# Causal mask of a quad-head attention moved from VectorE and GpSimd onto TensorE

### What does this kernel compute?

```python
# 2048 tokens, 128 channels, 16 heads, 8 channels per head
q = concat([q_c, rope(q_e)]); k = concat([k_c, rope(k_e)])
scores = einsum('bhqd,bhkd->bhqk', q, k) / sqrt(8)
causal = tril(ones((t, t), bool))
scores = where(causal, scores, -inf)
att = softmax(scores, axis=-1)
y = einsum('bhqk,bhkd->bhqd', att, v)
x = x + y.reshape(b, t, c) @ Wc
```

### What was edited?

The mask becomes a second matmul that accumulates into the same PSUM columns. In the first pass each diagonal chunk gets `cmaskT` transposed times the identity over its last 128 columns; in the second pass each diagonal block gets the identity times `cmaskT` over its first 128 columns. Both are 128 x 128 x 128 in bf16. The masked maximum on VectorE becomes the plain reduction, the GpSimd step CAUSAL and its semaphore go, the values wait for the exponential itself, and the mask tile `maskw` with its making goes.

```diff
@@ -121,7 +121,6 @@
             mx0 = sb("mx0", [P, 2, GT, 4, GROUPS], F32, s)
             mxm0 = sb("mxm0", [P, 2, GT, 4], F32, s)
             rden0 = sb("rden0", [P, 2, GT, 4], F32, s)
-            maskw = sb("maskw", [P, GW], F32, s)
         sb("region_a0w", [P, 8 * P])
         wc_hi = sb("wc_hi", [P, C], F32R)
         wc_lo = sb("wc_lo", [P, C], F32R)
...
@@ -271,8 +270,6 @@
         y1t_ps = sem("y1t_ps")
 
         mask_step = sem("mask_step")
-        maskw_done = sem("maskw_done")
-        causal_done = sem("causal_done")
         qm_done = sem("qm_done")
         bm_done = sem("bm_done")
         raw_done = sem("raw_done")
...
@@ -1073,8 +1070,6 @@
                         at = s_at(before[g] + 4 * min(kt, 4 * g) + sum((4, 3, 2, 1)[:max(kt - 4 * g, 0)]))
                         add(at, "S", g, kt, 0)
                         add(at + 0.48 * min(4, 4 * g + 4 - kt), "S", g, kt, 1)
-                        if kt >= 4 * g:
-                            add(at + 0.49 * min(4, 4 * g + 4 - kt), "CAUSAL", g, kt)
                         if kt == 1 and g:
                             add(at + 1.51, "TO", g - 1)
                             if quad == QUADS - 1:
...
@@ -1092,7 +1087,6 @@
                 for g in range(GROUPS):
                     add(before_at(before[3] + 16 * (g + 1)) + (2 if g < 3 else 0.1), "VQ", g)
                     add(before_at(before[3] + 16 * (g + 1)) + 2 if g < 3 else m_at(before[3]) + 1, "KS", g)
-            steps.append((0.5, 0, "MW"))
             steps = sorted(steps, key=lambda s: s[0])
 
             placed, users = [], []
...
@@ -1147,10 +1141,7 @@
         def a0_pe_values(pe, quad, g, kt):
 
             jd, u = a0_jd(g, kt), a0_unit(g, kt)
-            if kt >= 4 * g:
-                pe.wait_ge(causal_done, 16 * quad + kt + 1)
-            else:
-                pe.wait_ge(exp0_done, SS * quad + 4 * u + 4 + CREDIT)
+            pe.wait_ge(exp0_done, SS * quad + 4 * u + 4 + CREDIT)
             if kt == 4 * g:
                 pe.wait_ge(vq_done, 4 * quad + g + 1)
             if kt == 0:
...
@@ -1175,7 +1166,11 @@
                     pe.wait_ge(qm_done, 8 * quad + 2 * g + 2)
                     pe.wait_ge(tqk_done, 8 * quad + 2 * g + 2)
                 o = ps[:, bank, 0:k1 - k0]
-                nc.tensor.matmul(o, qT_m[:, g % 2, hd, t * P:(t + 1) * P], kT_m[:, k0:k1], start=True, stop=True).then_inc(mx_ps, 1)
+                diag = k1 == (g * GT + t + 1) * P
+                last = nc.tensor.matmul(o, qT_m[:, g % 2, hd, t * P:(t + 1) * P], kT_m[:, k0:k1], start=True, stop=not diag)
+                if diag:
+                    last = nc.tensor.matmul(o[:, k1 - k0 - P:], cmaskT[:], identb[:], start=False, stop=True)
+                last.then_inc(mx_ps, 1)
             elif kind == "TB":
                 g, = args
                 pe.wait_ge(nm_done, 4 * quad + g + 1)
...
@@ -1193,7 +1188,11 @@
                     i = 4 * u + hd
                     keys, queries = kT_s[:, kt * P:(kt + 1) * P], qT_b[g % 2][hd]
                     pe.wait_ge(exp0_done, SS * quad + (i - 2 if i > 2 else 0) + CREDIT)
-                    nc.tensor.matmul(ps[:, 4 + i % 3, jd * P:], keys, queries[:, jd * P:], start=True, stop=True).then_inc(s0_ps, 1)
+                    diag = kt >= 4 * g
+                    last = nc.tensor.matmul(ps[:, 4 + i % 3, jd * P:], keys, queries[:, jd * P:], start=True, stop=not diag)
+                    if diag:
+                        last = nc.tensor.matmul(ps[:, 4 + i % 3, jd * P:(jd + 1) * P], identb[:], cmaskT[:], start=False, stop=True)
+                    last.then_inc(s0_ps, 1)
                 if half and kt:
                     a0_pe_values(pe, quad, g, kt - 1)
                 elif half and g:
...
@@ -1295,18 +1294,10 @@
                 route0_act(act, f0b_r)
 
         def a0_dve_step(dve, quad, kind, args, bank, before_it):
-            first = quad == 0
             if kind == "MX":
                 g, t, hd, c, k0, k1, item = args
                 dve.wait_ge(mx_ps, MXS * quad + item + 1)
-                w = k1 - k0
-                if k1 == (g * GT + t + 1) * P:
-                    if first and item == 0:
-                        dve.wait_ge(maskw_done, 2)
-                    nc.vector.tensor_tensor_reduce(out=ps[:, bank, 0:w], in0=ps[:, bank, 0:w], in1=maskw[:, GW - w:], scale=1.0, scalar=NEG, op0=ALU.add, op1=ALU.max,
-                                                   accum_out=mx0[:, g % 2, t, hd, c:c + 1]).then_inc(mx_done, 1)
-                else:
-                    nc.vector.tensor_reduce(out=mx0[:, g % 2, t, hd, c:c + 1], in_=ps[:, bank, 0:w], axis=AX.X, op=ALU.max).then_inc(mx_done, 1)
+                nc.vector.tensor_reduce(out=mx0[:, g % 2, t, hd, c:c + 1], in_=ps[:, bank, 0:k1 - k0], axis=AX.X, op=ALU.max).then_inc(mx_done, 1)
             elif kind == "MC":
                 g, = args
                 dve.wait_ge(mx_done, MXS * quad + 8 * (g + 1) * (g + 2) + MX_CREDIT)
...
@@ -1356,19 +1347,6 @@
                 wait_apart(pool, stack_step, 16 * quad + 4 * g + 4 + 4, pool_turn)
                 for o, src, at, half in ((qs, q, 2, 0), (ks, k, 1, 0)):
                     nc.gpsimd.tensor_tensor(o[:, :, :, at * DH:(at + 1) * DH], src, o[:, :, :, 0:DH], ALU.subtract).then_inc(stack_done, 1)
-            elif kind == "MW":
-                pool.wait_ge(pj_step, 2 * GROUPS)
-                nc.gpsimd.memset(maskw[:], 0.0).then_inc(maskw_done, 1)
-                pool.wait_ge(maskw_done, 1)
-                nc.gpsimd.affine_select(out=maskw[:, GW - P:], in_=maskw[:, GW - P:], compare_op=ALU.is_ge, fill=NEG, base=0,
-                                        pattern=[[-1, P]], channel_multiplier=1).then_inc(maskw_done, 1)
-            elif kind == "CAUSAL":
-                g, kt = args
-                jd, u = a0_jd(g, kt), a0_unit(g, kt)
-                pool.wait_ge(exp0_done, SS * quad + 4 * u + 4 + CREDIT)
-                diagonal = prob[:, (u % 2) * 4:(u % 2) * 4 + 4, jd * P:(jd + 1) * P]
-                nc.gpsimd.affine_select(out=diagonal, in_=diagonal, compare_op=ALU.is_ge, fill=0.0, base=0,
-                                        pattern=[[0, 4], [1, P]], channel_multiplier=-1).then_inc(causal_done, 1)
             elif kind == "MASK":
                 of, g, pair = args
                 loaded, moved, src = (tqk_done, qm_done, qn_a[:]) if of == "TQ" else (tb_done, bm_done, qn_b[:])
```

### What did one profiled run look like?

The page is one execution under the profiler, slowest core; times in us unless marked ns, Lnnn a source line. Parts: engine busy times, 40 slices in busy tenths (PEclk is TensorE's granted clock), DMA queues, the critical chain, the costliest instruction groups (busy, mean ns, idle before and its releaser), DMA issues.

```text
span 1588.1 us, 22827 instructions
## 1 busy us (share of the span) xinstructions
PE 1429.9 (90%) x7100; PEld 1016.9 (64%) x7100; DVE 1148.6 (72%) x2685; ACT 956.1 (60%) x1645; POOL 412.8 (26%) x536
## 2 busy tenths in 40 slices
PE   4899995999999999999989999788897799879887
PEld 3677784555555555555467777566675688757666
DVE  5567776987777777776247778877878677777765
ACT  3578882156767667667768888545543455445454
POOL 6100002343153252231000005644442000034444
PEclk9999998799999999999989999989998899999999
DMA  6211110000000000000013111222221000022222
GB/s 176 55 41 41 40 41 0 1 1 1 1 1 1 1 1 1 1 1 1 1 40 135 41 40 54 81 81 77 84 102 52 28 20 13 28 80 87 101 80 80
DMA packets 23935, 67.87 MB, mean 43 GB/s; under 512 B 2592, under 2 KB 13088, under 8 KB 19552
## 3 DMA queue, kind: packets, MB, share of 16 engines
q1 hardware_dynamic: 23120, 66.67, 12.0%
q10 hardware_dynamic: 720, 0.04, 0.0%
HBM read 65.26 MB, written 1.44 MB: 42 GB/s over the span
## 4 chain that ended last, share of the span: by engine, by line
PE 65%; DVE 18%; ACT 7%; issue 7%; POOL 2%; DVEq 0%; DMA 0%; ACTq 0%; POOLq 0%
PE ps L460 12%; PE ps L461 11%; PE ps L462 11%; PE ps L1178 9%; PE ps L1196 8%; PE ps L1159 8%; DVE hs L939 3%; ACT hs_hi L883 2%; DVE xn L436 1%; DVE hs_lo L915 1%; PE ps L1589 1%; DVE nt L422 1%; ACT prob L1281 1%; DVE ps L1306 1%; PE ps L536 1%
## 5 line engine op out<-in xcount | busy, mean ns | idle before, releaser
L1281 ACT ACTIVATE prob<-ps 128x512 f32<-128x512 f32 (+3 forms) x640 | 299.7, 539 | 130.9 <-PE ps L1196 128.3
L1309 DVE TENSOR_REDUCE mx<-ps 128x1 f32<-128x384 f32 (+2 forms) x384 | 220.1, 602 | 64.2 <-PE ps L1178 63.6
L1178 PE MATMUL ps<-kT_m,qT_m 128*128 128x512 f32 (+3 forms) x640 | 219.4, 423 | 6.0 <-DVE mx L1306 2.2
L727 ACT ACTIVATE h<-ps,b1T 128x512 f32<-128x512 f32 x256 | 165.8, 682 | 75.0 <-PE ps L462 66.4
L1178 PEld LDWEIGHTS ps<-kT_m,qT_m 128*128 128x128 f32 x640 | 116.2, 197 | 127.8 <-DVE mx L1309 58.6
L738 DVE TENSOR_TENSOR h_lo<-h,h_hi 128x1024 fp32r<-128x1024 f32 x128 | 158.5, 1240 | 46.7 <-ACT h_hi L732 46.5
L915 DVE TENSOR_TENSOR hs_lo<-hs,hs_hi 128x512 fp32r<-128x512 f32 x136 | 122.5, 901 | 87.0 <-ACT hs_hi L883 86.3
L1306 DVE CUSTOM_DVE_ANT_0 ps<-ps,maskw 128x512 f32<-128x512 f32 (+3 forms) x256 | 156.0, 625 | 36.4 <-PE ps L1178 36.0
L837 POOL TENSOR_TENSOR sgw<-sg,cwb1a 128x512 f32<-128x512 f32 x64 | 87.6, 1372 | 301.4 <-ACT sg L901 299.5
L1159 PE MATMUL ps<-prob,vq 128*32 128x512 f32 (+3 forms) x1280 | 150.1, 541 | 1.4 <-POOL prob L1370 1.1
L883 ACT ACTIVATE hs_hi<-hs 128x512 fp32r<-128x512 f32 x136 | 85.7, 630 | 100.6 <-DVE hs L939 94.5
(11 more groups left out here) (232 smaller groups left out, 2937.7 us busy)
## 6 DMA issues: line engine op xcount, KB each, us to landing
cwb<-cwd SPq DMA_DIRECT2D x32, 512.0 KB, 3.6
cwb1a<-cwd SPq DMA_DIRECT2D x16, 1024.0 KB, 4.6
cwb1b<-cwd SPq DMA_DIRECT2D x16, 1024.0 KB, 4.6
wraw<-in_W SPq DMA_DIRECT2D x16, 256.0 KB, 3.4
m1raw<-in_m SPq DMA_DIRECT2D x1, 3264.0 KB, 11.9
tabq<-in_rope SPq DMA_DIRECT2D x8, 256.0 KB, 3.2
tabk<-in_rope SPq DMA_DIRECT2D x4, 512.0 KB, 4.2
a0raw<-in_a0down SPq DMA_DIRECT2D x1, 1536.0 KB, 13.4
```

The source lines that it names most:

```text
L727: nc.scalar.activation(h[:, c, :], ps[:, c, :], ACT.Gelu, bias=b1T[:, e * CH + c:e * CH + c + 1]).then_inc(h_done, 1)
L1178: nc.tensor.matmul(o, qT_m[:, g % 2, hd, t * P:(t + 1) * P], kT_m[:, k0:k1], start=True, stop=True).then_inc(mx_ps, 1)
L1281: nc.scalar.activation(prob[:, (u % 2) * 4 + hd, jd * P:], ps[:, 4 + i % 3, jd * P:], ACT.Exp, scale=SCALE0).then_inc(exp0_done, 1)
L1309: nc.vector.tensor_reduce(out=mx0[:, g % 2, t, hd, c:c + 1], in_=ps[:, bank, 0:w], axis=AX.X, op=ALU.max).then_inc(mx_done, 1)
```

### What were the times without the change?

| what | value |
|---|---|
| median of 3 runs | 1587.04 us (1586.62 to 1589.78) |
| profiled execution: its time, its span | 1589.78 us, 1588.1 us |
| TensorE (PE) busy, matmuls | 1429.9 us (90%), 7100 |
| VectorE (DVE) busy | 1148.6 us (72%) |
| ScalarE (ACT) busy | 956.1 us (60%) |
| GpSimd (POOL) busy | 412.8 us (26%) |
| chain that ended last | PE 65%, DVE 18%, ACT 7%, issue 7%, POOL 2% |

### What did the forecast say?

The prediction took TensorE to bound the attention stage. Masks 56 us, less 6 for the zeroing, 4 for the maxima and 13 absorbed in gaps, gave +33 us, 1620 us, between 1598 and 1642.

### Did it help?

New time over old: 1.016, so slower.

The changed kernel takes 1613.26 us (median of 4 runs, 1611.98 to 1617.17) against 1588.41 us before: 24.9 us or 1.6% more, ratio 1.016, 95% interval 1.0134 to 1.0184. The profiled execution has a span of 1610.1 us.

What follows compares the result with a forecast made beforehand.

Steps and rivals of the forecast that it cites:

- TensorE as the limit: Attention stage, 520 to 570 us: TensorE busy 49.67 of 50 us, against 38.03 for VectorE and 34.51 for ScalarE.
- The price of a mask: Both attention passes: 512 added 128-column matmuls at 0.11 us each, partly the next matmul's weight load, 56 us of TensorE work.
- What the pauses absorb: Attention chain: of 18 us for ScalarE and issue, largely gaps where TensorE waits on the diagonal, 13 us absorbed.
- What the removed work gives: Attention chain: GpSimd's zeroing goes, 5.6 us, and 4 of 9 us for VectorE's maxima are won.
- The other side: Attention: masked maxima hold TensorE up 31.5 us, masks cost 28 us, gaps absorb 15: 1563 us; chance of faster 0.1.

### Why was the prediction right, and which of its terms were not?

The forecast was 1620 us, slower than before, with 1598 to 1642 as the range; the kernel took 1613.3 us. The direction, the reason and the range held: TensorE bounds this attention, the 512 mask matmuls go onto it, and what leaves VectorE and GpSimd hardly counts. Its +33 us came out as +24.9 us. Of its terms the price of the masks had its size; what the pauses absorb was twice as large as forecast, and what the removed work gives about half.

**The main cause.** The 512 mask matmuls stand on the engine that sets the pace. With all of them left out and everything else of the change kept, the kernel took 1583.5 us and a quad of four heads in the middle 120.9 us; with them 1613.3 us and 129.5 us. 128 masks per quad cost 8.6 us, 0.067 us each. Over the whole attention that is 31.3 us (521.7 to 553.0 us).

The matmuls of that quad, read from the recorded end of one to the end of the next, divide its length. Work is the sum of the steps as they usually are for their columns and for the matmul ahead (0.23 us for 512 columns, for one); pauses are what single steps have above that:

| middle quad, us | length | TensorE's work | its pauses |
|---|---|---|---|
| before | 121.7 | 113.1 | 8.0 |
| the change without its masks | 120.9 | 113.1 | 7.3 |
| the change in the first pass alone | 125.9 | 120.7 | 4.6 |
| the change in the second pass alone | 124.6 | 119.6 | 4.4 |
| the change | 129.5 | 127.2 | 1.5 |
| the change with every mask twice | 135.7 | 134.3 | 0.6 |

**TensorE as the limit: right, but not by the busy time.** The prediction read 49.67 us busy in 50. A middle quad before shows TensorE busy 120.01 of 121.67 us, and yet it had 8 us of pauses. The recorded matmuls contain their drain and overlap, so they cover pauses in which nothing new is issued. The Trainium skill, "Perfetto Trace Analysis", in the note at its head, calls matmul busy time a bad metric because matmuls are pipelined. This trace agrees: the quad without masks was recorded as 99.0% busy, and 14 us more of TensorE's work made it only 8.6 us longer.

**The price of a mask: right on the average, and in part by luck.** The prediction took 0.11 us each, 56 us, from 128-column matmuls that follow each other with float32 weights of their own, partly the mask and partly the next full matmul's weight load. The work of a quad grew by 14.1 us for 128 masks, 0.11 us each; at that price 512 are 57 us. But no mask has this price, it is the mean of two. Here are three pieces of the first pass after, of 512 columns without a mask ahead of it, its mask, and 512 columns behind that mask:

```profile
496.45 0.23 PE ps L1170
496.68 0.07 PE ps L1172
496.75 0.29 PE ps L1170
```

That is 0.07 + 0.06 = 0.13 us, and so it is for 90 of the 128 masks of a quad. The other 38 cost little more than their own 0.07 us: 15 stand ahead of the values' matmuls and 7 ahead of transposes, which hardly get longer by it, and 16 stand behind a score of 128 columns, where the next matmul was just as much longer before the change. The kernel before shows that without any mask: two scores of 128 columns (0.06 and 0.11 us), then a matmul of 512 columns in the first pass (L1178), which takes 0.29 us instead of 0.23:

```profile
578.99 0.37 PE ps L1178
579.36 0.17 PE ps L1196 x2
579.53 0.29 PE ps L1178
```

So it isn't the change from bf16 to float32 that makes the full matmul longer, but the short one ahead of it. Cutting the mask from 128 columns to 32 left the sum of the mask and the matmul behind it as it was (0.07 + 0.28 against 0.03 + 0.33 us) and gave a quad 0.9 us, where its columns alone would have given 5 us. The explanation that fits is the following full matmul's weight load, which has only the short one to hide behind: float32 loads follow each other at 0.11 us here, and less 0.05 us for 128 columns that leaves 0.06 us, less 0.01 us for 32 columns 0.10 us, as estimates; the full matmul was longer by 0.06 and by 0.10 us. A second mask right behind the first cost 0.05 us, its columns, and left the full matmul at 0.28 us. The records have these loads from 300 to 780 us (count, then busy us and mean ns):

```profile
L1170 PEld LDWEIGHTS ps<-kT_m,qT_m 128*128 128x128 f32 x593 | 107.0, 194 | 104.2 <-DVE mx L1300 90.1 <-issue 7.9 <-ACT qn_b L1272 0.6
...
L1172 PEld LDWEIGHTS ps<-identb,cmaskT 128*128 128x128 bf16 x225 | 21.8, 97 | 36.8 <-issue 26.8
```

The float32 load is recorded at twice the bf16 one, and it is the float32 one that lies behind the short matmul. The Trainium skill, "TensorE: Matmul & The Clock Gate", section "LDWEIGHTS (loading the stationary operand)", gives a load of 128 columns as 128/1.2 = 107 ns; that agrees with the 0.11 us at which 128-column matmuls with float32 weights follow each other here. Its section "Weight-path perf modes — Fast Weight Load (FWL) and DoubleRow" has non-float32 weights of 128 columns load about twice as fast, and the two rows, 194 and 97 ns, agree.

**What the pauses absorb: the term that was most out.** The prediction let the pauses of TensorE take up 13 us. Against the quad without masks, 14.1 us more work made 8.6 us more length: the masks filled 5.6 us of pauses in every quad, which fell from 7.3 to 1.5 us. In the whole attention it is 57 - 31 = 26 us, by the estimate of 57 us. Of the 7.3 us, 5.3 us stood ahead of scores of the second pass, which waited for exponentials; the rest stood mostly in the first pass, behind its maxima. They are nearly used up: a second mask in each place, 7.0 us more work in a quad, made it 6.2 us longer.

**What the removed work gives: sized too high.** The prediction took 5.6 us for GpSimd's zeroing, since it stood on the chain with 1.4%, and 4 us for the maxima. With both removed and no masks put in, a quad shortened by 0.7 us and the attention by 5.1 us, 2.3 us of it in the opening. In the full kernel's time it was 7.4 us (ratio 0.9957, 0.9940 to 0.9973). A reading that fits is that GpSimd's pieces of 0.63 us had been one of two things that ended together: with the zeroing gone the chain passes through the exponentials and maxima, and the pauses of the middle quad fell only from 8.0 to 7.3 us.

Put together by these measures, the attention's sum is 57 (masks) - 26 (filled pauses) - 5 (removed work) = 26 us, where the prediction had 56 - 13 - 10 = 33. The two wrong terms erred in opposite directions, and that helped the total.

**Both passes share the loss.** With only the first pass changed the kernel took 1599.8 us and a quad grew 4.2 us, with only the second 1600.2 us and 3.0 us; both together 7.8 us. Each fills pauses of its own, 3.5 and 3.6 us by the table, and both together 6.6 us.

**The other side.** The strongest way to a gain was that the masked maxima really held TensorE up, by the 31.5 us for which weight loads hung on them, and that the masks cost half: 1563 us. The run without any mask refutes it: with plain maxima alone the weight loads waited on VectorE as long in total (81.0 us from 340 to 740 us, against 49.8 + 31.5 = 81.3 us for the two kinds of maxima before), and the time fell 7 us, not 37. A waiting weight load is not a waiting TensorE while a matmul ahead of it still runs.

What stays open: how the 7.4 us of the removed work divide between the maxima and the zeroing, and whether bf16 weights in the full matmuls would lower the price of a mask, as the weight-load reading says. Neither was tried.

### What carries over to other kernels?

A short matmul between full ones costs its own columns and also what it uncovers of the next one's weight load; here that nearly doubled the price of 90 masks in 128, and making the short one shorter gave next to nothing back. Price it by the pieces of the full matmul with and without a short one ahead of it, and count in how many places a full matmul really follows. Where an engine bounds a stage, moving work onto it costs the moved work less the pauses that it fills (here 57 less 26 us), and busy time doesn't show these pauses. To free an engine that is only just last on the chain gives less than its share there: leave the moved work out in a run to see both. Masks can be grouped to save weight loads only if the next engine doesn't then wait for the first block.

### What did the runs show that was not expected?

- A mask of 32 columns costs nearly as much as one of 128 (quads of 128.4 against 129.2 us on the average), while a second mask of 128 columns behind the first costs only 0.05 us.
- TensorE's records were 99.0% busy in a quad that still took up 5.6 us more work without growing by it.
- Grouping scores and masks by two shortened the scores (0.29 us for two of 256 columns against 0.17 us each) and took 1.8 us of work off a quad, but lengthened it by 1.5 us, because the exponentials started later.
